# Query window copies of 127 rows cut into 112 and 15, table stores and border loads cut at row 112

**Profiler page.** One profiled execution on the slowest core, in us unless ns is written; L12 is line 12 of the kernel. 1 busy time (PEld: TensorE's weight loads), 2 busy tenths in 40 slices (PEclk: granted clock), 3 DMA queues, 4 the chain that ended last, 5 costly groups with the idle time before them and its releaser, 6 DMA issues. The chain is left out here.

```text
span 6833.6 us, 46372 instructions
## 1 busy us (share of the span) xinstructions
PE 4400.8 (64%) x13931; PEld 2599.9 (38%) x13931; DVE 1513.1 (22%) x3448; ACT 893.3 (13%) x2359; POOL 904.9 (13%) x913
## 2 busy tenths in 40 slices
PE   6689999999999989979912333333333333333775
PEld 3344455555555547755501222222222222222443
DVE  7520100111001133332201112121221211122602
ACT  2000000011000012322200101010100101011121
POOL 5774000000000000000010111111111111110012
PEclk9899999999999989989955555555555555555788
DMA  6943233232332320013331212112212121121122
GB/s 221 290 130 78 95 101 101 88 100 82 101 101 90 109 69 0 0 54 130 130 109 46 61 54 68 59 57 63 63 57 63 56 64 57 57 65 45 61 82 88
DMA packets 357510, 571.99 MB, mean 84 GB/s; under 512 B 63767, under 2 KB 308677, under 8 KB 354136
## 3 DMA queue, kind: packets, MB, share of 16 engines
q1 hardware_dynamic: 252044, 401.19, 17.4%
q0 software_dynamic: 53312, 116.35, 6.0%
q10 hardware_dynamic: 52033, 52.89, 2.6%
HBM read 453.59 MB, written 116.96 MB: 83 GB/s over the span
## 5 line engine op out<-in xcount | busy, mean ns | idle before, releaser
L1597 PE MATMUL bank<-c_q_win,c_selT 128*128 128x256 f32 x832 | 459.4, 651 | 1870.2 <-DMA c_q_win<-q_dram 1870.2
L1390 POOL DMA_INDIRECT c_rows<-kv_dram,c_idx x416 | 415.5, 999 | 5122.1 <-ACT c_idx L1489 2847.1
L1597 PEld LDWEIGHTS bank<-c_q_win,c_selT 128*128 128x128 f32 x832 | 194.1, 290 | 2084.0 <-DMA c_q_win<-q_dram 1231.2
L783 PE MATMUL bank<-a_ring,hr 128*128 128x448 f32 (+1 forms) x2100 | 816.2, 550 | 85.6 <-DMA a_ring<-a_dram 82.7
L783 PEld LDWEIGHTS bank<-a_ring,hr 128*128 128x128 f32 (+1 forms) x2100 | 403.5, 194 | 492.0 <-issue 475.9
L783 PE MATMUL bank<-a_ring,x 128*128 128x448 f32 (+1 forms) x1400 | 535.5, 543 | 2.9 <-ACT x L489 2.9
L420 POOL DMA_INDIRECT a_dram<-wt,addr x416 | 410.4, 987 | 197.2 <-issue 115.6
L697 DVE SCALAR_TENSOR_TENSOR g_scratch<-bank,b_hh,g_scratch 128x448 f32<-128x448 f32 x70 | 47.9, 684 | 1601.0 <-PE bank L808 1601.0
L1516 DVE TENSOR_TENSOR c_prod<-c_rows,bank 128x512 f32<-128x512 f32 x208 | 138.1, 683 | 1057.2 <-PE bank L1597 1057.1
L783 PEld LDWEIGHTS bank<-a_ring,x 128*128 128x128 f32 (+1 forms) x1400 | 265.5, 191 | 268.6 <-issue 264.7
L808 PE MATMUL bank<-hT,w_hh 128*128 128x448 f32 x840 | 350.6, 540 | 2.9 <-DVE g_scratch L701 2.9
(11 more groups left out here) (330 smaller groups left out, 4531.6 us busy)
## 6 DMA issues: line engine op xcount, KB each, us to landing
a_ring<-a_dram SPq DMA_DIRECT2D x140, 1120.0 KB, 5.4
c_q_win<-q_dram SPq DMA_DIRECT2D x416, 127.0 KB
kv_dram<-tab SPq DMA_DIRECT2D x25, 2000.0 KB
a_dram<-zero_row SPq DMA_DIRECT2D x7, 5600.0 KB, 19.6
a_ring<-a_dram ACTq DMA_DIRECT2D x35, 1120.0 KB, 10.3
said<-kw_dram SPq DMA_DIRECT2D x37, 512.0 KB, 7.6
x_w<-in_L_ffn_w_dram SPq DMA_DIRECT2D x16, 1024.0 KB
g_scratch<-kw_dram SPq DMA_DIRECT2D x19, 512.0 KB, 7.3
```

The source lines that it names most:

```text
L783: mm = pe.matmul(agg_bank[n % 2][f][:, 0:CH], hr[l % 2][0:m, t, f * P:(f + 1) * P], ring[0:m, (n * KGS + g) % AG, t % KG, :], start=(t == ...
L1390: pool.indirect_dma_start(out=rows[:, u, k, :], out_offset=None, in_=kv_dram, in_offset=bass.IndirectOffsetOnAxis(ap=idx[:, u * 4 + k:u * ...
L1597: i = pe.matmul(q_bank[(2 * u + h) % 4][:, k % 2 * D:(k % 2 + 1) * D], selT[:, u % 2, k, :], q_win[:, slot, :], start=True, stop=True)
```

**Starting point.**

| what | value |
|---|---|
| median time | 6837.06 us |
| time of the profiled execution | 6835.38 us |
| its span | 6833.6 us |
| mean granted TensorE clock, whole span | 0.785 |
| busy: TensorE, VectorE, ScalarE, GpSimd | 4400.8, 1513.1, 893.3, 904.9 us |
| L1597 matmuls (query spread), 832 records | busy 459.4 us, idle before them 1870.2 us, ended by the DMA into q_win |
| L1390 gathers, 416 | busy 415.5 us, mean 999 ns |
| `phase_attend`, first instruction | at 3460.01 us |
| 6300 to 6400 us, after it | TensorE busy 82.97 us, GpSimd 0.00 |

**Computes.**

```python
q_att = jnp.einsum('nhd,rhde->rnhe', q, relation_att)
v_msg = jnp.einsum('nhd,rhde->rnhe', v, relation_msg)
aw_q_edge = q_att[etype, col_idx]
msg_edge = v_msg[etype, row_idx]
attn_score = jnp.sum(aw_q_edge * k[row_idx], axis=-1)
score = attn_score * (relation_pri[etype] / SQRT_DK)
m = jax.ops.segment_max(score, col_idx, num_segments=n)
ex = jnp.exp(score - m[col_idx])
denom = jax.ops.segment_sum(ex, col_idx, num_segments=n)
alpha = ex / denom[col_idx]
agg = jax.ops.segment_sum(alpha[..., None] * msg_edge, col_idx, num_segments=n)
out = _typed_matmul(agg.reshape(n, OUT_DIM), a_linears, node_type)
```

**Modification.** Each copy of 127 window rows becomes a copy of rows 0 to 111 and a copy of rows 112 to 126; with the single last row, three copies fill a slot, and the semaphore counts become 48 a slot. The table stores of `phase_tables` and the load of `phase_project`, 125 partitions each, become 112 and 13. The copy that fills `agg_dram` with zeros runs over 128 partitions and 3200 rows in place of 125 and 3125. Arithmetic is the same.

```diff
--- before.py
+++ after.py
@@ -29,6 +29,7 @@
 QUADS, BT, BEHIND = 8, 16, 6
 EB, ITERS = ET // BT, ET // (4 * QUADS)
 S_STEPS = 9
+SPRAY = 112
 ACTIVATION, SP = mybir.EngineType.Activation, mybir.EngineType.SP
 PAD_DST = 3348
 LAYERS = 5
@@ -1214,7 +1215,9 @@
                 sp.wait_ge(summed, t * 8 + 12)
                 sp.dma_start(q_dram[rows, :], qkv[:, k, 0:D]).then_inc(q_stored[k], 16)
                 sp.wait_ge(te, t * MAPS + (MAPS + 2))
-                sp.dma_start(kv_rows[rows], tab[:, k].rearrange("p r w d -> p (r w d)")).then_inc(t_stored[k], 16)
+                flat = tab[:, k].rearrange("p r w d -> p (r w d)")
+                sp.dma_start(kv_rows[bass.ds(t * TP, SPRAY)], flat[0:SPRAY]).then_inc(t_stored[k], 16)
+                sp.dma_start(kv_rows[bass.ds(t * TP + SPRAY, TP - SPRAY)], flat[SPRAY:TP]).then_inc(t_stored[k], 16)
 
             with sp.Fori(0, PAIRS) as j:
                 store(j * 2, 0)
@@ -1222,8 +1225,8 @@
             store(NT - 1, 0)
             sp.wait_ge(q_stored[0], 16 * (PAIRS + 1))
             sp.wait_ge(q_stored[1], 16 * PAIRS)
-            sp.wait_ge(t_stored[0], 16 * (PAIRS + 1))
-            sp.wait_ge(t_stored[1], 16 * PAIRS)
+            sp.wait_ge(t_stored[0], 32 * (PAIRS + 1))
+            sp.wait_ge(t_stored[1], 32 * PAIRS)
 
         @block.scalar
         def _(act):
@@ -1232,7 +1235,7 @@
                 for n in range(2):
                     act.copy(kvT[:, k, n], s.bank[4][:, n * FH * TP:(n + 1) * FH * TP].rearrange("p (f n) -> p f n", f=FH)).then_inc(kv, 1)
                 if j is not None:
-                    wait_own(act, s, t_stored[k], j * 16)
+                    wait_own(act, s, t_stored[k], j * 32)
                 for m in range(MAPS):
                     h = m % HEADS
                     act.wait_ge(tm, t * MAPS + (m + 1))
@@ -1412,12 +1415,13 @@
                     slot = (u * 4 + k) % 8
                     if k % 2 == 0:
                         wait(sp, q_done, j * (QUADS * 2) + (u * 2 + k // 2 - 3))
-                    sp.dma_start(q_win[0:P - 1, slot, :], q_dram[bass.ds(regs[0][slot], P - 1), :]).then_inc(q_in[slot], 16)
+                    sp.dma_start(q_win[0:SPRAY, slot, :], q_dram[bass.ds(regs[0][slot], SPRAY), :]).then_inc(q_in[slot], 16)
+                    sp.dma_start(q_win[SPRAY:P - 1, slot, :], q_dram[bass.ds(regs[0][slot] + SPRAY, P - 1 - SPRAY), :]).then_inc(q_in[slot], 16)
                     sp.dma_start(q_win[P - 1:P, slot, :], q_dram[bass.ds(regs[1][slot], 1), :]).then_inc(q_in[slot], 16)
 
             regs = [None, None]
             sp.wait_ge(up, 3)
-            sp.dma_start(agg_dram[0:N].rearrange("(p t) n -> p t n", p=TP), aggT[0:TP, 0, 0:D].unsqueeze(1).to_broadcast([TP, NT, D])).then_inc(zeroed, 16)
+            sp.dma_start(agg_dram[0:NPAD].rearrange("(p t) n -> p t n", p=P), aggT[:, 0, 0:D].unsqueeze(1).to_broadcast([P, NT, D])).then_inc(zeroed, 16)
             for u in range(QUADS):
                 windows(0, u, "first")
             with sp.Fori(1, ITERS) as j:
@@ -1593,7 +1597,7 @@
                     wait(pe, prod_done, j * (QUADS * 2) + (2 * u + h - 3))
                     for k in range(2 * h, 2 * h + 2):
                         slot = (u * 4 + k) % 8
-                        wait(pe, q_in[slot], j * (4 * 32) + (u // 2 + 1) * 32)
+                        wait(pe, q_in[slot], j * (4 * 48) + (u // 2 + 1) * 48)
                         i = pe.matmul(q_bank[(2 * u + h) % 4][:, k % 2 * D:(k % 2 + 1) * D], selT[:, u % 2, k, :], q_win[:, slot, :], start=True, stop=True)
                     i.then_inc(q_done, 1)
 
@@ -1791,7 +1795,9 @@
 
         @block.sync
         def _(sp):
-            sp.dma_start(rows[:, :, :], agg_dram[0:N].rearrange("(t p) n -> p t n", p=TP)).then_inc(rows_in, 16)
+            by_tile = agg_dram[0:N].rearrange("(t p) n -> p t n", p=TP)
+            sp.dma_start(rows[0:SPRAY], by_tile[0:SPRAY]).then_inc(rows_in, 16)
+            sp.dma_start(rows[SPRAY:TP], by_tile[SPRAY:TP]).then_inc(rows_in, 16)
 
         @block.vector
         def _(dve):
@@ -1835,7 +1841,7 @@
                     mm_.then_inc(mm, 1)
 
             pe.wait_ge(w_in, 16 * TYPES)
-            pe.wait_ge(rows_in, 16)
+            pe.wait_ge(rows_in, 32)
             turn(0)
             turn(1)
             for i in range(NT):
```

**Predicted.** It took TensorE's wait for window copies on one DMA engine as the bound, then TensorE: 104 units of 7.9 us plus start, 880 us for about 2780. With 10 us elsewhere, 6837 - 1910 = 4927, predicted 4930 us, range 4820 to 5180.

**Outcome.** Change in run time: -28.7%.

The kernel takes 4876.23 us after the change (median of four runs, 4874.32 to 4876.8) where the kernel before takes 6838.88 us (four runs). The ratio is 0.7128 with a 95% interval of 0.7116 to 0.7141: 1963 us less. The span of the profiled execution fell from 6833.6 to 4872.5 us, by 1961.1 us.

A forecast was written before the change was run, and what follows sets the result against it.

The forecast's parts named there:

- The prediction's step to this effect: Attention loop: 127-row window copies all use one DMA engine; 112 rows spread, costing 0.4 us of sixteen engines, not 5.85 of one.
- The step that named the next limit: Attention loop after the change: TensorE comes next, 7.1 us a unit, 7.9 us with handovers and gathers sharing the engines.
- 0.8 us of handovers: Attention loop: allowance for handovers and GpSimd's gathers in the same DMA engines, taking a unit from 7.1 to 7.9 us.
- something that could hold a unit at 10 us: Attention loop: three issues a tile on one queue, or late gathers, giving 5150 us; no separate chance given.
- GpSimd was put at 3.9 us a unit: Attention loop: GpSimd's work a unit, 3.9 us, claimed to be less than TensorE's 7.1 us.
- The step that the table stores give nothing and the zero fill and the border load 10 us together: Outside the loop's copies: stores give nothing, TensorE being busy 194 of 200 us; fill and border load perhaps 10 us.
- the forecast's own sum of 4927 us: Whole kernel: 6837 - 1910 = 4927 us, from 1900 us in the attention loop and 10 us elsewhere.
- The units were put at 820 us: Attention loop: 104 units of four tiles at 7.9 us each take 820 us.
- The start was put at 60 us: Attention loop: its start, added to the 820 us of units, makes some 880 us in place of about 2780.
- The strongest way to the other side: Attention loop: cut copies stay on one engine, a third copy adds 250 us, near 7090 us; slower had chance 0.03.

**Why the prediction was right, and where its steps missed.**

The forecast was 4930 us with a range of 4820 to 5180 us, and the measured 4876 us lies in it, 54 us below the point.

The main cause of the gain is that each copy of 127 partition rows had run on a single DMA engine, and that its 112-row part is now shared out over many. The prediction's step to this effect held. Before, the copy queue had 6.2% of 16 engines, one sixteenth being 6.25%, and TensorE stood idle 1870 us for it. With the window copies alone cut at row 112 the kernel took 4931.66 us, which is 1908 of the 1963 us gained. With the same three copies cut at row 113 it took 6624.52 us: 113, like 127, has no divisor up to 16 but one, and the attention loop stayed bound by one engine, at 2569 us against 2776 before and 872 with the cut at 112. The Trainium skill states the rule on the page "DMA: Bandwidth & Descriptors", where it explains why a DMA increments its semaphore by 16: the transfer uses the largest number of engines up to 16 that divides the slowest dimension of both sides, and 127 partitions give one. The traces agree for 127 and 113 rows (6.2% and 7.0% of 16 engines, hold-ups of 5 and 4 us), and with 112 rows the queue had 24.6% of 16 engines, which is nearly four engines' time and more than one can give.

The step that named the next limit missed. I put it at TensorE, with 7.1 us of work a unit (four tiles of 128 edges, four windows) and 0.8 us of handovers. The steady 7.7 us a unit is the time of SyncE, which issues the copies: three issues a window at 0.5 us each, register loads, key copies and the turn of the loop fill the 61.9 us that eight units take. With one copy of 128 rows a window, without the separate last row, the loop fell from 847 to 616 us and the kernel to 4654 us; with a fourth copy of one row a window, whose issue takes 0.32 us of the queue, the loop rose by 132 us to 979 us and the kernel to 5004 us, and 416 x 0.32 is 133 us. I had named three issues on one queue only as something that could hold a unit at 10 us, and had not priced them. That the two sums, 7.9 and 7.7 us, came out alike is chance.

The same step mis-sized TensorE. Its 7.1 us a unit were added from isolated pieces of the stalled trace: 1.06 us of transposes and 3.20 us of messages, in a stretch with a granted clock of 0.57, and four times 0.70 us for one window's product. Once fed, at a clock of 0.98 to 1.00, TensorE takes 0.60, 1.95 and 1.89 us for the three, 4.4 us a unit. Over the whole loop its work is 595 us at a granted clock of 0.80, 5.7 us a unit, and 482 us at 0.94, 4.6 us a unit, in the kernel with one copy a window.

GpSimd was put at 3.9 us a unit, its busy time alone. Between two gathers in a row it stands 0.30 us more, and in the kernel with one copy a window, where its gathers are the limit, a unit takes it 5.5 us. After the change this stayed below the 7.7 us of SyncE, so the miss cost nothing.

The step that the table stores give nothing and the zero fill and the border load 10 us together missed. They gave 55 us. TensorE does hide the stores, all but the last: the loop waits until it has landed. Between its last table product and its first work in the loop TensorE stands idle 30.5, 30.3 and 30.3 us in the three kernels that store 125 partitions in one copy (the one before and the two with the window copies alone cut), and 11.8, 12.8 and 12.8 us in the three that store 112 and 13 (the changed one and its two variants). The zero fill stands ahead of the first windows on the same queue, which came 44.7 us behind it before and 16.8 us after. And the border load kept TensorE waiting 39.3 us before and 26.5 us after, as the groups of the two kernels show (busy and mean ns, then the idle time before them):

```profile
L1825 PE MATMUL bank<-ident,a_rows 125*128 125x125 f32 x50 | 9.8, 288 | 39.3 <-DMA a_rows<-agg_dram 39.3
```

```profile
L1831 PE MATMUL bank<-ident,a_rows 125*128 125x125 f32 x50 | 9.8, 288 | 26.5 <-DMA a_rows<-agg_dram 26.5
```

So the time came out 51 us below the forecast's own sum of 4927 us from several small parts. The units were put at 820 us, and SyncE issued the 416 windows in 796 (3468.0 to 4264.2). The start was put at 60 us, and 51 us lie ahead of the first and behind the last issue. The last table store, put at nothing, let the loop begin 16 us earlier, and the border load gave 3 us more than was allowed for it and the fill together. The table store, the fill and the border load were not undone one by one: the split among the three is read from the traces, and only their sum of 55 us is shown, by the kernel with the window copies alone.

The strongest way to the other side, 7090 us with all copies on one engine and a third one to pay, did not come even where the first copy stayed on one engine: the kernel cut at 113 issues three copies and is 214 us faster than before.

**What to carry to other kernels.**

When a DMA queue's share stands at one sixteenth and an engine waits for its copies, look at the number of partition rows: cut the copy so that almost all rows lie in a piece that is shared out, here 112 of 127 (7 x 16), or make it 128. Every further copy costs an issue on its queue, here 0.3 to 0.5 us, so count the issues a step before you call the compute engine the next limit. A large transfer at the boundary of two phases can have nothing that hides it: here TensorE stood idle 30 us for the last table store in one piece and 12 us in two, while the same stores cost nothing in the middle of the phase.

**What the runs showed of the hardware.**

- A DMA engine moved about 22 GB/s with rows of 1 KB: 127 KB in 5.85 us. The border load of 3.2 MB in 125 partitions took 29.0 us from issue (6288.0) to TensorE's start (6317.0), 110 GB/s, which is five times that, and 125 has 5 as its largest divisor up to 16. In 112 and 13 partitions it took 16.1 us (4342.8 to 4358.9), 199 GB/s.
- The issue of a window copy is short (0.23 us), but the issue behind it on the same queue was held 5.1 us behind 127 rows and 4.2 us behind 113, against 0.33 us behind 112. A hold alone does not prove a copy on one engine, though: the four issues of key copies behind the zero fill of 3.2 MB took 13 us with the fill over 128 partitions (42 us over 125). Read it together with the queue's share.
- The second copy of one row right behind the first, from the same place in DRAM to another tile, was issued 0.32 us after it, where the issues of a window's other copies stood 0.41 to 0.52 us apart.
- TensorE's granted clock was the lower the longer it waited for copies: 0.57 in the loop before, 0.72 with the fourth copy, 0.80 after, 0.94 with one copy a window, and TensorE's busy time for the same loop was 885, 671, 595 and 482 us, though the work was the same.
